# A values group moved behind the third second-pass matmul in an attention kernel

**Profile.** The page is one execution under the profiler, slowest core; times in us unless marked ns, Lnnn a source line. Parts: engine busy times, 40 slices in busy tenths (PEclk is TensorE's granted clock), DMA queues, the critical chain, the costliest instruction groups (busy, mean ns, idle before and its releaser), DMA issues.

```text
span 1033.1 us, 15910 instructions
## 1 busy us (share of the span) xinstructions
PE 853.4 (83%) x4993; PEld 275.7 (27%) x4993; DVE 808.8 (78%) x897; ACT 678.8 (66%) x1251; POOL 198.0 (19%) x155
## 2 busy tenths in 40 slices
PE   2899988888888888888888888888889987477494
PEld 2444432222221221222122122212222213244253
DVE  6555669999897987989798799979994208898977
ACT  2644338878786786777678678777787776254360
POOL 5267610000000000000000000000000006474844
PEclk9999969999998998999899999989999698697788
DMA  5152131112211112221112212112011101010001
GB/s 148 36 101 64 41 70 21 40 21 57 67 30 42 42 39 58 34 61 30 42 42 58 53 23 58 30 41 71 21 42 43 42 1 53 11 31 10 10 21 31
DMA packets 33731, 44.85 MB, mean 43 GB/s; under 512 B 8340, under 2 KB 23204, under 8 KB 32136
## 3 DMA queue, kind: packets, MB, share of 16 engines
q1 hardware_dynamic: 30408, 42.49, 17.7%
q10 hardware_dynamic: 2784, 1.58, 0.6%
q0 software_dynamic: 480, 0.14, 0.1%
HBM read 26.10 MB, written 13.63 MB: 38 GB/s over the span
## 4 chain that ended last, share of the span: by engine, by line
PE 48%; ACT 19%; DVE 18%; issue 12%; DMA 1%; ACTq 1%; SPq 0%; DVEq 0%
PE ps L1150 25%; ACT probs L731 16%; PE ps L1137 10%; DVE arena L943 5%; PE ps L1018 4%; DVE negmax L843 4%; PE ps L1108 3%; PE ps L1035 3%; DVE qa L927 1%; DVE arena L953 1%; ACTq L730 1%; DMA xres<-_attn_hidden_states_dram 1%; PE ps L999 1%; DVE arena L935 1%; ACT ctx_raw L719 1%
## 5 line engine op out<-in xcount | busy, mean ns | idle before, releaser
L843 DVE TENSOR_REDUCE negmax<-ps 128x1 f32<-128x1024 f32 x512 | 604.3, 1219 | 124.3 <-PE ps L1108 121.8
L731 ACT ACTIVATE probs<-ps 128x512 f32<-128x512 f32 x1024 | 533.3, 604 | 162.2 <-PE ps L1137 157.3
L1137 PE MATMUL ps<-qb,kb 50*128 50x512 bf16 x1024 | 321.0, 394 | 51.6 <-ACT probs L731 49.4
L1108 PE MATMUL ps<-ka,qa 48*128 48x512 bf16 x1024 | 332.6, 393 | 10.3 <-DVE nm_parts L856 7.3
L1150 PE MATMUL ps<-probs,v_st 128*32 128x512 f32 x2048 | 283.4, 626 | 29.9 <-ACT probs L731 9.8
L1137 PEld LDWEIGHTS ps<-qb,kb 50*128 50x128 bf16 x1024 | 78.1, 95 | 377.3 <-ACT probs L731 328.9
L607 POOL TENSOR_TENSOR xnT<-xnT 64x1024 f32<-64x1024 f32 x8 | 19.7, 2467 | 640.7 <-DMA xnT<-r_scr 640.7
L1018 PE MATMUL ps<-xnT,wT 128*128 128x512 f32 x192 | 95.4, 625 | 14.7 <-ACT arena L662 12.4
L587 POOL TENSOR_TENSOR arena<-arena 128x512 f32<-128x512 f32 x48 | 69.5, 1454 | 152.8 <-ACT arena L664 151.8
L1108 PEld LDWEIGHTS ps<-ka,qa 48*128 48x128 bf16 x1024 | 76.1, 94 | 81.7 <-DVE negmax L843 61.6
L1150 PEld LDWEIGHTS ps<-probs,v_st 128*32 128x32 f32 x2048 | 41.0, 109 | 112.1 <-ACT probs L731 97.8
(11 more groups left out here) (109 smaller groups left out, 464.9 us busy)
## 6 DMA issues: line engine op xcount, KB each, us to landing
qa<-q_near SPq DMA_DIRECT2D x16, 256.0 KB, 4.1
qb<-q_near SPq DMA_DIRECT2D x16, 256.0 KB, 4.3
v_st<-arena SPq DMA_DIRECT2D x16, 256.0 KB, 4.0
c_scr<-ctx_raw SPq DMA_DIRECT2D x16, 256.0 KB, 2.1
xres<-_attn_hidden_states_dram SPq DMA_DIRECT2D x8, 256.0 KB, 6.5
q_near<-arena SPq DMA_DIRECT2D x32, 64.0 KB
q_far<-arena SPq DMA_DIRECT2D x32, 64.0 KB
qa<-q_far SPq DMA_DIRECT2D x16, 128.0 KB, 4.1
```

What stands on the lines that cost most here:

```text
L731: nc.scalar.activation(probs[:, g % 2, k, :], ps[:, b_bank(g, k), :], ACT.Exp).then_inc(exp_done, 1)
L843: nc.vector.tensor_reduce(negmax[:, par, h, tt:tt + 1], ps[:, slot:slot + 2, :], AX.XY, ALU.max, negate=True).then_inc(max_taken, 1)
L1108: mm = nc.tensor.matmul(ps[:, 2 * (pos % 2) + half, :], qa[rows, par, h, tt * P:(tt + 1) * P], ka[rows, par, half * CH:(half + 1) * CH], s ...
L1137: nc.tensor.matmul(ps[:, b_bank(g, k), :], kb[rows, par, kt * P:(kt + 1) * P], qb[rows, par, 4 * slot + k, :], start=True, stop=True).then ...
```

**Starting point.**

- time, median of 3 runs: 1037.39 us (1037.05 to 1038.3)
- the profiled execution: time / span: 1035.08 us / 1033.1 us
- TensorE matmuls busy: 853.4 us, 83%
- VectorE busy: 808.8 us, 78%
- ScalarE busy: 678.8 us, 66%
- 375 to 500 us of the span: PE / DVE / ACT busy: 107.02 / 106.59 / 93.53 us of 125
- the same stretch: granted TensorE clock: 0.96 of full speed
- chain of work that ended last: PE / ACT / DVE: 48% / 19% / 18%

**Computes.**

```python
B, T = 4, 1024; NUM_HEADS = 16; HEAD_DIM = 8
q = (hidden_states @ Wq.T + bq) * SCALING
k = hidden_states @ Wk.T
v = hidden_states @ Wv.T + bv
q = q.reshape(bsz, tgt_len, NUM_HEADS, HEAD_DIM)
scores = jnp.einsum('bthd,bsd->bhts', q, k)
probs = jax.nn.softmax(scores, axis=-1)
ctx = jnp.einsum('bhts,bsd->bthd', probs, v)
ctx = ctx.reshape(bsz, tgt_len, EMBED_DIM)
return ctx @ Wo.T + bo
...
x = x + attention(layernorm(x)) + swiglu(layernorm(x))   # layer 0; layer 1 is a linear attention and a swiglu
```

**Patch.** In each turn the values group of the turn before was issued behind the second b matmul and the first-pass half that follows it (b0 a0 b1 a1 | pv | b2 a2 b3 a3). It is now issued behind the third b matmul and the first-pass half that follows that one (b0 a0 b1 a1 b2 a2 | pv | b3 a3). The transpose of the maxima, in the turns that have one, now stands ahead of the group. No computation, buffer or wait count changes.

```diff
@@ -1178,10 +1178,6 @@
                         b_score(i, g, k)
                         if more:
                             a_half(a, x % (2 * A_STEPS), i + 1, k)
-                    if g > 0:
-                        pv(i, g - 1)
-                    elif not is_first(i):
-                        pv(i - 1, 2 * GROUPS - 1)
                     if g == TURN_MAX:
                         turn_max(i, 1, a if more else UNITS * A_STEPS, (x + 1) % 2)
                     if g == GROUPS + TURN_MAX and not is_last_pair(i):
@@ -1194,6 +1190,10 @@
                             if k == 0 and g == GROUPS + TURN_MAX:
                                 pe.wait_ge(nm_step, MROWS * (2 * i + 3))
                             a_half(a + 1, (x + 1) % (2 * A_STEPS), i + 1, k)
+                        if k == 0 and g > 0:
+                            pv(i, g - 1)
+                        elif k == 0 and not is_first(i):
+                            pv(i - 1, 2 * GROUPS - 1)
                     if is_last_pair(i) and g in (PROJECT_AT, PROJECT_AT + 2):
                         project_ctx(0, (g - PROJECT_AT) // 2)
```

**Estimate beforehand.** No engine is full; a loop of waits sets the period, lengthened to 2.94 us through the maximum. +87 us, -6 us in the last turns, +15 us for split maxima, some 3 us off: about +93 us, 1130 us, range 1108 to 1152.

**Outcome.** The kernel now needs 14.9% more time.

| | before | after |
|---|---|---|
| time, median | 1037.22 us (1035.63 to 1038.3, 4 runs) | 1191.68 us (1187.36 to 1196.04, 4 runs) |
| ratio to before | | 1.1491, interval 1.1441 to 1.154 |
| the profiled execution: time / span | 1035.08 / 1033.1 us | 1187.36 / 1185.4 us |
| mean granted TensorE clock of that execution | 0.937 | 0.901 |

The kernel became 15% slower, about 154 us. The predicted time was 1130 us, with 1152 us as the upper end of the range.

The account below looks back on a forecast made before the run.

Parts of the forecast that it names:

- The mechanism: Turns with first-pass work: splitting a first-pass step around the group closes a 2.94 us loop, about 0.37 us more per turn, +87 us.
- the loop through the exponentials: Period before: group, third second-pass matmul, two exponentials, next group, 2.56 us; the change takes one exponential out, giving 2.27 us.
- The hop from the half to the group: Last term of the longer loop: the first-pass half ahead of the values group takes about 0.22 us.
- The release after the maximum: Longer loop, between maximum and waiting first-pass half: about 0.1 us, estimated from the 0.11 us between exponential and group.
- taking 3 us off the sum: Correction to the total: 0.1 us for the release is probably a little much, so some 3 us come off.
- The turns with a transpose: 15 turns whose first half also waits for the split maxima: about 1 us more in each, +15 us.
- The last turns: The last 22 of 256 turns, without first-pass work, follow the short loop of 2.27 us: -6 us.
- The way to the other side: Maxima run far ahead, moved half finds its slot free: 0.29 us saved per turn, about 985 us; faster: 3%.

**Why the prediction was right in kind and wrong in size.**

It forecast 1130 us, 93 us slower; measured were 1191.68 us, 154 us slower. The mechanism was right. Two steps of the sum failed: it had no term for TensorE's clock, which cost about 32 us, and it took 0.22 us for the first-pass half ahead of the group where the trace shows 0.31 us, which with smaller slips in the same loop makes 28 us. Together they are 60 us; by the profiled spans the kernel grew by 152.3 us, 59 us more than forecast, and the remaining terms nearly cancel.

**The main cause was named rightly.** The first-pass scores have two slots, so the first half of a step waits for the maximum of the same step of the turn before. The change put this first half ahead of the values group and left the second half behind it. So each group waited for a maximum that could only start after the group before it: group, half, maximum, half, group, 3.05 us per turn where the loop through the exponentials took 2.56 us. With the group in its old place and only the first-pass step split around it the kernel took 1193.35 us; with the group in its new place and the step kept together behind it, 1007.67 us. The split costs the time; the place of the group by itself gains 2.7%. By the trace, 0.494 us (3.054 less 2.56) in each of 232 turns is 115 of the 150.8 us that this part of the kernel grew.

**The hop from the half to the group was under-sized.** The prediction made the loop 2.94 us, with 0.22 us from the half that stands ahead of the group to the group, which is the distance of two matmuls of one kind. The trace shows 0.31 us from that half to the group and 0.46 us, not 0.44, from the other half to its maximum. The release after the maximum was 0.10 us, just as estimated, so taking 3 us off the sum for it was wrong. Growth per turn was 0.49 us and not 0.37 us (2.94 less 2.56 is 0.38, a slip of 0.01): 0.12 us in 234 turns, 28 us. The Trainium skill ("TensorEngine Tiling (Array Packing)", Key Properties) says that changing the tiling mode drains TensorE, while tiles of one mode run in parallel. The trace agrees in direction: a second-pass and a first-pass matmul on different rows start within 0.01 us of each other, but the group, on column tiles, follows 0.31 us after the half, where the next matmul of the half's own kind follows after 0.22 us. No run separated the drain from other delays.

**The clock was missing from the sum.** All terms were read at full clock. From the first values group to the 233rd, the granted clock fell from 0.97 to 0.91 of full speed: more time at the lower of its two levels, 1.2 GHz in place of 2.4. TensorE's busy share there fell from 554.39 / 635.20 = 87% to 645.58 / 786.00 = 82%, though its slower matmuls raised the busy time. A turn wholly at the lower level takes 4.36 us in place of 3.05, since 1.31 us more go to the matmuls in the loop.

Turn by turn, from the start of one group to the next, the two traces show the price. Apart from the turns with a transpose and those at the ends of the pairs, 34 turns of the changed kernel had a slowed group and took 39.1 us more than as many plain turns; before, there were 11, with 8.5 us. Another 1.6 us lie inside the turns with a transpose. That is 32 us for the clock. Before the clock fell, TensorE had waited 1 to 2 us at a time, at the end of a pair or behind a transpose. Behind the long waits at the ends of the pairs the kernel before was back at full clock after one to two turns, the changed one after two to three. Behind the 14 transposes the clock never fell in the kernel before, nor with the group moved and the step kept together; it fell 11 times in the changed kernel, 11 times with the step split and the group in its old place, and 3 times with two extra matmuls in each turn's idle time. With these the same stretch ran at 0.96 and was 22.6 us shorter, though it did more work; as a whole time, 1178.85 us, that run's interval overlaps the changed kernel's. Since they also shortened the second wait behind a transpose from 1.03 to 0.59 us, it stays open whether the short waits of every turn or these long ones pulled the clock down. The Trainium skill ("TensorE: Matmul & The Clock Gate", A second HAM failure mode: psum-queue depth-cycling) says that frequent short idling between groups of matmuls makes the clock oscillate between the two levels. The trace agrees with that section in part: 0.91 with the idle time, 0.96 with some of it filled, but each fall came behind a long wait.

**The turns with a transpose were sized well.** Forecast was 1 us more in each of 15, 15 us together. Only 14 of the 15 still have first-pass work. They take 4.68 us at full clock, 1.63 us above a plain turn, where they had been 3.11 to 3.28 us, on average 0.65 us above: some 0.97 us more each, 14 us. The transpose of one such turn, in the trace after:

```profile
502.37 0.28 PE L999 MATMUL ps<-ident,negmax 128*32 128x128 f32 x1 [0.91 <-DVE negmax L843]
...
502.58 0.39 PE L1137 MATMUL ps<-qb,kb 50*128 50x512 bf16 x1
...
504.00 0.60 PE L1108 MATMUL ps<-ka,qa 48*128 48x512 bf16 x1 [1.03 <-DVE nm_parts L856]
```

TensorE waits 0.91 us for the maximum and 1.03 us for the split of the maxima, and the clock falls: the matmul at 504.00 takes 0.60 us where that at 502.58 took 0.39.

**The last turns gained less than forecast.** Without first-pass work a turn went from 2.56 to 2.39 us and not to 2.27, because from the third matmul to the group it is 0.32 us and not 0.22: -3.5 us, where -6 us had been forecast. One such turn of the changed kernel:

```profile
985.45 1.06 PE L1150 MATMUL ps<-probs,v_st 128*32 128x512 f32 x8
...
987.52 0.39 PE L1137 MATMUL ps<-qb,kb 50*128 50x512 bf16 x1 [0.26 <-ACT probs L731]
...
987.84 1.06 PE L1150 MATMUL ps<-probs,v_st 128*32 128x512 f32 x8
```

The parts close. The loop gives 115 us, the clock 32 us and the transposes 14 us. Against them stand 10 us of delays at the middles and ends of the pairs (24 us above plain turns before, 14 us now), which the longer turns hid and the prediction did not have. That is 151 us, against 150.8 us measured in the turns with first-pass work; -3.5 us in the last turns, +2.0 us ahead of the first group and +3.0 us behind the last give the 152.3 us between the two spans, 1033.1 and 1185.4 us.

**The way to the other side did not come.** The prediction gave about 985 us for the case that the maxima run so far ahead that the moved half finds its slot free. They cannot: the maximum that it waits for starts only 0.46 us after the half behind the previous group.

**What to carry to other kernels.**

When a long block moves in an in-order queue, list not only what it waits for but what stands directly ahead of it and where the other half of that work stands: two halves of one buffered step on either side of a block put the consumer of the step into the block's loop. Moved behind one half of the step, the block made the kernel 15% slower; moved with both halves kept behind it, the kernel gained 2.7%. When a change lengthens the waits in a stage that already drops to the half clock now and then, add a term for the clock, from the length of the loop at each level.

**What the runs showed of the hardware that was not expected.**

More matmuls made a stretch shorter: 468 extra ones, in idle time, went with a clock of 0.96 in place of 0.91 and 763.4 us in place of 786.0 us, in one trace of each; the mean clock of the four runs of each points the same way. VectorE's maximum and the release, 1.28 us of the loop, do not change with TensorE's clock, yet at the half clock the loop grows by 43% (3.05 to 4.36 us), since group, half and hand-over to the next engine are all on it. And the same last turns, which hold the same instructions in both kernels, took 64.4 us at a clock of 0.89 in one execution and 78.0 us at 0.68 in the other, where the clock stayed at half for 50.40 us with TensorE busy 49.71 us of them. So a difference of up to some 14 us between two such kernels can be the clock alone.
